# Mixing stage of an adaLN attention and expert block: transposes issued one tile ahead of projection and gate product

## The chip, the cores and the metric

One core of a Trainium2 chip runs the kernel. The metric is the device time of one execution in microseconds (us). Each time is told either as the median of plain runs or as that of one execution recorded by the hardware profiler. The engines are PE (TensorE, with PEld its weight loads), DVE (VectorE), ACT (ScalarE), POOL (GpSimd) and SP (SyncE, which here only requests transfers).

## What is computed

Inputs are x (2 x 2048 x 512, fp32), attention weights, and eight experts of which each token uses two. Cut to what matters:

```python
sa, ca, ga, sb, cb, gb = split(silu(c) @ wmod)          # ga, gb pushed away from zero
h = layernorm(x) * (1 + ca) + sa
x = x + ga * attention(h, Wq, Wk, Wv, Wo)               # causal, biased by sqrt of the distance
h = layernorm(x) * (1 + cb) + sb
scores = h @ gate_w.T + gate_b + bias                   # 8 experts
top_scores, top_idx = top_k(scores, 2)
comb = one_hot(top_idx) weighted by softmax(top_scores)
y = sum over experts of comb * (w2 @ silu(w1 @ h + b1) + b2)
return x + gb * y
```

The change touches only the stage that computes the attention's output projection, the residual x, the second layernorm and the scores with their two best experts. All of it is fp32.

## The kernel before

The program runs in stages, one after another, with all engines brought together in between: modulation, projections, attention (most of the time), then **mixing** (`mix_and_gate`), routing, and the experts. Mixing goes over 32 tiles of 128 tokens. In the words below P(k) is the projection of tile k (`project`, L875, four products of 128x512), T(k) its four transposes (`transposes`, L884) and G(k) its gate product (`gate`, L892, four products with 8 output columns); in the trace each fp32 product of P and G shows as two matmuls. Each engine follows a program of its own, in a fixed order, and waits at semaphores:

- **PE**: P(0) to P(6) first (LEAD is 7), and then for every tile l of a body of eight: T(l), P(l+7), G(l). P(k) needs its attention tile `g_ot` in SBUF and a free PSUM bank, which DVE's residual of tile k-4 frees (L878). T(k) needs the normalised tile `g_hn` of DVE (L886) and its PSUM bank, free once ACT has copied tile k-2 (L887). G(k) needs ACT's copy `g_ht` of tile k (L894).
- **DVE**: for each group of four tiles the residuals (`residual`, L931: projection plus x, and its statistics), then `ln.deviation` for the four together, which waits once for ACT's square root, and then for each of the four in turn `norm` of the new tile (L939, lines 121 and 126) and `choose` of the tile four earlier (L948: score, best two). `norm` of tile k waits until T(k-4) has read its buffer of `g_hn` and until that buffer's store to `h2_dram` has landed (L942, L943). `choose` waits for G (L952).
- **ACT**: `transposed` (L995) copies T(k) from PSUM to `g_ht`, then requests the store of x1 to `out`, then that of `g_hn` to `h2_dram`. The root of the next group stands behind the first tile of each group of four (L1012), so the copies of the group's other tiles, and their stores, come after it.
- **SP**: for each tile k (L849) the load of `g_ot`, which waits for P(k-8), and then that of x into `g_xt`, which waits until the store of x1 of tile k-8 has landed and `norm` of that tile has read it. The requests stand in one queue, so the load of `g_ot` for tile k+1 is requested only after that of x for tile k. After each eight tiles comes `fetch`, one 1408 KB slice of the experts' first weights (`w<-w_t` in the trace, L1589).

Of the kernel before, what the change touches and what calls it, by code (L numbers as in the profile page):

```python
# [790 lines left out]
def mix_and_gate(nc, x, o_dram, wo_t, gate_w_t, gate_b, gate_bias, ident, rows_bc, top_v, top_i, out, h2_dram,  # L791
# [5 lines left out]
    BODY = 2 * SUP  # L797
    with ExitStack() as ctx:
# [39 lines left out]
        with nc.Block() as block:  # L838

            @block.sync  # L840
            def _(sp):
                sp.dma_start(wo[:, 0:G, :], wo_t.rearrange("(g p) n -> p g n", p=P)).then_inc(wo_in, 16)
                sp.dma_start(wo[:, G:2 * G, :], wo_t.rearrange("(g p) n -> p g n", p=P)).then_inc(wo_in, 16)
                sp.dma_start(idn[:], ident).then_inc(const_in, 16)
                sp.dma_start(gw[:], gate_w_t.rearrange("(c p) e -> p c e", p=P)).then_inc(const_in, 16)
                sp.dma_start(gb[:, 0, :], gate_b.partition_broadcast(P)).then_inc(const_in, 16)
                sp.dma_start(gb[:, 1, :], gate_bias.partition_broadcast(P)).then_inc(const_in, 16)

                def load(n, l):  # L849

                    k = n * BODY + l

                    sp.wait_ge(proj_done, k + 1)
                    sp.dma_start(ot[:, l % RO, :, :],
                                 o_dram[bass.ds(n // 2 * G, G), bass.ds(n % 2 * BODY + l, 1), :, :]
                                 .rearrange("g o p t -> p (g o) t")).then_inc(o_in[l % RO], 16)

                    sp.wait_ge(x1_out[l % RX], (n + 1) * 16)
                    sp.wait_ge(norm_done, k + 1)
                    sp.dma_start(xt[:, l % RX, :], x[bass.ds(k * P, P), :]).then_inc(x_in[l % RX], 16)  # L860

                with sp.Fori(0, NT // BODY) as n:
                    for l in range(BODY):
                        load(n, l)
                    fetch(sp, n)

            @block.tensor
            def _(pe):
                pe.sem_inc(proj_done, RO)
                pe.sem_inc(tp_done, RH)  # L870
                pe.sem_inc(gate_done, RT)
                pe.wait_ge(const_in, 4 * 16)
                pe.wait_ge(wo_scaled, B * G)

                def project(n, l):  # L875
                    k = n * BODY + l
                    pe.wait_ge(o_in[l % RO], (n + 1) * 16)
                    pe.wait_ge(x1_done, k + 1)  # L878
                    for g in range(G):
                        w = wo[:, bass.ds(n // 2 * G + g, 1), :].rearrange("p o n -> p (o n)")  # L880
                        last = nc.tensor.matmul(pp[l % RP][:], ot[:, l % RO, g, :], w, start=(g == 0), stop=(g == G - 1))  # L881
                    last.then_inc(proj_done, 1)

                def transposes(n, l):  # L884
                    k = n * BODY + l
                    pe.wait_ge(h_done, k + 1)  # L886
                    pe.wait_ge(ht_done, k + 1)  # L887
                    for c in range(C):
                        last = nc.tensor.transpose(tp[l % RT][:, c, :], hn[:, l % RH, c * P:(c + 1) * P], idn[:])
                    last.then_inc(tp_done, 1)  # L890

                def gate(n, l):  # L892
                    k = n * BODY + l
                    pe.wait_ge(ht_done, RT + k + 1)  # L894
                    pe.wait_ge(score_done, k + 1)
                    for c in range(C):
                        last = nc.tensor.matmul(pg[l % 2][:, 0:E], ht[:, l % RT, c, :], gw[:, c, :],
                                                start=(c == 0), stop=(c == C - 1))
                    last.then_inc(gate_done, 1)

                def body(n, more):
                    for l in range(BODY):
                        transposes(n, l)
                        if l + LEAD < BODY:
                            project(n, l + LEAD)
                        elif more:
                            project(n + 1, l + LEAD - BODY)
                        gate(n, l)

                for l in range(LEAD):  # L910
                    project(0, l)
                with pe.Fori(0, NT // BODY - 1) as n:
                    body(n, True)
                body(NT // BODY - 1, False)

            @block.vector
# [740 lines left out]
```

## Time and profile before

| what | value |
|---|---|
| median of 3 runs | 2074.01 us (2072.56 to 2074.69) |
| the profiled execution | 2075.65 us |
| its span | 2073.9 us |
| PE busy over the span | 91% |
| DVE busy over the span | 73% |
| ACT busy over the span | 59% |
| mean granted clock of TensorE | 0.95 of full speed |

The profiled execution took 1.64 us more than the median, and 1.75 us of it lie outside its span. Mixing begins at about 1367 us of the span and its last score is chosen at about 1570 us. In the timelines a row is a run of instructions of the same line; its start is in microseconds from the span's start.

### The profile page before, as it was taken

The numbers are of one execution on the slowest core, as the hardware profiler recorded it, in microseconds if no ns is written. First come the engines' busy times: TensorE is split into PE (matmuls) and PEld (weight loads), VectorE is DVE, ScalarE is ACT, GpSimd is POOL, SyncE is SP. The second block draws the span as 40 slices with busy tenths as digits, with TensorE's granted clock in tenths as the row PEclk, the third lists the DMA queues.
The fourth block names the chain that finished last, engine by engine and source line by source line (L and its number), as shares of the span: only waits on it lengthen the run. The fifth ranks groups of instructions, "written<-read, shape, count | busy, mean of one in ns | idle before, by whom it ended". The sixth has DMA issues, their size and how long they took to land. (4 is left out here: it accounts for less than half of the span.)

```text
span 2073.9 us, 49163 instructions
## 1 busy us (share of the span) xinstructions
PE 1895.8 (91%) x17520; PEld 1366.2 (66%) x17521; DVE 1510.5 (73%) x3313; ACT 1219.2 (59%) x2287; POOL 301.5 (15%) x340
## 2 busy tenths in 40 slices
PE   2999699999999999999999999959884599999996
PEld 0555378888888888888888888835453355555553
DVE  3555188888888888888888888837775566666665
ACT  0222189999999999999999999901112422222221
POOL 0000000001010000000000000000000145444553
PEclk7999889999999999999999999979985699999998
DMA  7443512121121121211211211045767155555554
GB/s 274 144 151 132 157 31 68 32 53 48 50 52 51 30 71 30 71 30 50 50 50 31 69 40 40 9 162 180 225 200 236 36 93 92 94 92 91 92 94 61
DMA packets 119231, 184.64 MB, mean 89 GB/s; under 512 B 19469, under 2 KB 70669, under 8 KB 116249
## 3 DMA queue, kind: packets, MB, share of 16 engines
q1 hardware_dynamic: 78072, 97.48, 16.9%
q0 software_dynamic: 20224, 46.74, 11.9%
q10 hardware_dynamic: 20736, 37.76, 5.1%
q8 instruction: 126, 2.06, 0.4%
q14 instruction: 73, 0.59, 0.1%
HBM read 116.63 MB, written 65.30 MB: 88 GB/s over the span
## 5 line engine op out<-in xcount | busy, mean ns | idle before, releaser
L747 PE MATMUL a_t<-a_idn,a_xs 128*128 128x128 f32 x4352 | 630.6, 277 | 3.9 <-ACT a_pt L686 2.0
L670 ACT ACTIVATE a_xs<-a_xs,a_mn 128x1664 f32<-128x1664 f32 (+15 forms) x512 | 613.4, 1199 | 25.5 <-DVE a_mn L621 22.1
L621 DVE CUSTOM_DVE_ANT_0 a_xs<-a_s,a_dist 128x1024 f32<-128x1024 f32 (+7 forms) x512 | 497.7, 982 | 118.2 <-PE a_s L722 115.7
L747 PEld LDWEIGHTS a_t<-a_idn,a_xs 128*128 128x128 f32 x4352 | 494.9, 141 | 108.9 <-issue 49.0
L722 PE MATMUL a_s<-a_kp,a_qp 128*128 128x512 f32 (+3 forms) x1280 | 448.3, 416 | 23.8 <-DMA a_qp<-q_dram 18.2
L686 ACT ACTIVATE a_pt<-a_t 128x512 f32<-128x512 f32 x704 | 409.0, 595 | 83.9 <-PE a_t L747 78.8
L631 DVE COPY a_pt<-a_t 128x512 f32<-128x512 f32 x384 | 264.1, 688 | 58.1 <-PE a_t L747 56.0
L759 PE MATMUL a_o<-a_pt,v_all 128*32 128x128 f32 x8704 | 290.9, 275 | 0.0
L759 PEld LDWEIGHTS a_o<-a_pt,v_all 128*32 128x32 f32 x8704 | 221.9, 109 | 61.7 <-issue 47.0
L722 PEld LDWEIGHTS a_s<-a_kp,a_qp 128*128 128x128 f32 x1280 | 205.5, 193 | 42.6 <-DVE a_mn L621 21.5
L621 DVE CUSTOM_DVE_ANT_0 a_xs<-a_s,a_dist,a_mn 128x1024 f32<-128x1024 f32 (+7 forms) x256 | 206.9, 808 | 1.1 <-PE a_s L722 1.0
L587 POOL COPY a_recw<-a_rec 128x256 f32<-128x256 f32 x64 | 25.6, 401 | 1248.3 <-DVE a_rec L637 1248.3
L1387 PE MATMUL e_py<-w,e_hzt 128*128 x432 | 197.2, 592 | 0.7 <-ACT e_hzt L1425 0.7
L1369 PE MATMUL e_pz<-w,e_xtt 128*128 x576 | 183.1, 461 | 0.0
L1432 ACT ACTIVATE e_th<-e_z 128x352 f32<-128x352 f32 x72 | 35.7, 496 | 205.6 <-DVE e_z L1465 205.6
L881 PE MATMUL g_pp<-g_wo,g_ot 128*128 (+1 forms) x256 | 121.4, 623 | 32.5 <-DVE g_wo L925 23.6
L1521 POOL DMA_INDIRECT out<-e_ys,slot_row x72 | 115.1, 1598 | 203.8 <-DMA out<-e_ys,slot_row 184.9
L1387 PEld LDWEIGHTS e_py<-w,e_hzt 128*128 128x128 f32 x432 | 82.0, 190 | 84.8 <-issue 69.8
L1512 POOL DMA_INDIRECT e_xt<-h_dram,slot_token x72 | 92.0, 1278 | 297.1 <-PEq L1346 275.4
L1369 PEld LDWEIGHTS e_pz<-w,e_xtt 128*128 128x128 f32 x576 | 104.4, 191 | 46.0 <-issue 0.5
L422 PE MATMUL p_po<-p_ht,p_wq 128*128 128x512 f32 x256 | 117.6, 605 | 0.8 <-ACT p_ht L341 0.8
L1483 DVE SCALAR_TENSOR_TENSOR e_part<-e_yb,e_xt,rows_bc 128x512 f32<-128x512 f32 x144 | 102.0, 749 | 16.2 <-DVE e_yb L1477 16.2
(142 smaller groups left out, 1556.9 us busy)
## 6 DMA issues: line engine op xcount, KB each, us to landing
a_qp<-q_dram SPq DMA_DIRECT2D x256, 128.0 KB, 3.2
p_xt<-x SPq DMA_DIRECT2D x32, 256.0 KB, 3.2
q_dram<-p_hi ACTq DMA_DIRECT2D x32, 256.0 KB, 2.5
q_dram<-p_lo ACTq DMA_DIRECT2D x32, 256.0 KB, 2.8
a_kp<-k_dram SPq DMA_DIRECT2D x32, 256.0 KB, 5.9
o_dram<-a_os POOLq DMA_DIRECT2D x128, 64.0 KB, 1.8
g_ot<-o_dram SPq DMA_DIRECT2D x32, 256.0 KB, 3.5
g_xt<-x SPq DMA_DIRECT2D x32, 256.0 KB, 2.8
```

Of the source, the lines that this page charges most:

```text
L422: last = nc.tensor.matmul(po[bank][:], w, ht[:, u, c, :], start=(c == 0), stop=(c == C - 1))
L621: nc.vector.tensor_tensor_reduce(out=xs[:, n % XR, r, row:row + b - a], in0=sp_ps[hs % 2][:, 0:b - a], in1=dst[:, off + a:off + b], scale= ...
L631: nc.vector.tensor_copy(pt[:, s % PR, :], bank(n, b)[:]).then_inc(copied["D"], 1)
L670: nc.scalar.activation(xs[:, n % XR, r, a:b], xs[:, n % XR, r, a:b], ACT.Exp, scale=-1.0, bias=mn[:, n % XR, r, 1 + small:2 + small], accu ...
L686: nc.scalar.activation(pt[:, s % PR, :], bank(n, b)[:], ACT.Copy).then_inc(copied["A"], 1)
L722: last = nc.tensor.matmul(sp_ps[hs % 2][:, c - a:e - a], qp[:, pair.load % 2, r, h // 2, qb % 2 * P:(qb % 2 + 1) * P], kp[:, pair.u % 2, c ...
L747: last = nc.tensor.transpose(bank(n, b)[:, r * P:(r + 1) * P], xs[:, n % XR, r, b * P:(b + 1) * P], idn[:])
L759: last = nc.tensor.matmul(op[r * D:(r + 1) * D, small, :], v_all[:, pair.batch * NB + c, pair.group * D:(pair.group + 1) * D], pt[:, s % P ...
L881: last = nc.tensor.matmul(pp[l % RP][:], ot[:, l % RO, g, :], w, start=(g == 0), stop=(g == G - 1))
L1369: last = nc.tensor.matmul(pz[l % 2][:, 0:HF], xtt[:, l % 2, c, :], w1[:, c, bass.ds(e * HF, HF)], start=(c == 0), stop=(c == C - 1))
L1387: last = nc.tensor.matmul(py[l % 2][:], hzt[:, l % 2, c * P:(c + 1) * P], w2[:, c, bass.ds(e * DM, DM)], start=(c == 0), stop=(c == len(HC ...
L1521: pool.indirect_dma_start(out, bass.IndirectOffsetOnAxis(ap=slot_row[:, k:k + 1], axis=0), ys[:, k % RY, :], None, bounds_check=(NT + 1) * ...
```

## The change

PE's program in mixing issues T one tile earlier. T(0) comes after the seven leading projections; in the body the transposes of tile l+1 stand where those of tile l stood, ahead of P(l+7) and G(l). Programs of the other engines, buffers, and semaphore counts are as they were.

```diff
--- before.py
+++ after.py
@@ -900,7 +900,10 @@
 
                 def body(n, more):
                     for l in range(BODY):
-                        transposes(n, l)
+                        if l + 1 < BODY:
+                            transposes(n, l + 1)
+                        elif more:
+                            transposes(n + 1, 0)
                         if l + LEAD < BODY:
                             project(n, l + LEAD)
                         elif more:
@@ -909,6 +912,7 @@
 
                 for l in range(LEAD):
                     project(0, l)
+                transposes(0, 0)
                 with pe.Fori(0, NT // BODY - 1) as n:
                     body(n, True)
                 body(NT // BODY - 1, False)
```

PE in the loop's body, tiles 6 and 7 of the eight; g_tp0 and g_tp1 are the two PSUM buffers of the transposes (even and odd tiles), g_pp0 to g_pp3 those of the projections, g_pg0 and g_pg1 those of the gate products. Before:

```order
L889 MATMUL g_tp0<-g_idn,g_hn 128x128 x4
L878 REGISTER_ALU
L881 MATMUL g_pp1<-g_wo,g_ot 128x512 x4
L894 REGISTER_ALU
L897 MATMUL g_pg0<-g_gw,g_ht 128x8 x4
L889 MATMUL g_tp1<-g_idn,g_hn 128x128 x4
L878 REGISTER_ALU
L881 MATMUL g_pp2<-g_wo,g_ot 128x512 x4
L894 REGISTER_ALU
L897 MATMUL g_pg1<-g_gw,g_ht 128x8 x4
```

and now:

```order
L889 MATMUL g_tp1<-g_idn,g_hn 128x128 x4
L878 REGISTER_ALU
L881 MATMUL g_pp1<-g_wo,g_ot 128x512 x4
L894 REGISTER_ALU
L897 MATMUL g_pg0<-g_gw,g_ht 128x8 x4
L889 MATMUL g_tp0<-g_idn,g_hn 128x128 x4
L878 REGISTER_ALU
L881 MATMUL g_pp2<-g_wo,g_ot 128x512 x4
L894 REGISTER_ALU
L897 MATMUL g_pg1<-g_gw,g_ht 128x8 x4
```

The transposes ahead of a gate product used to be its own tile's (g_tp0, then g_pg0); now they are the next tile's (g_tp1, then g_pg0).

PE in the last body, around the last projection P(31) (g_pp3); before:

```order
L889 MATMUL g_tp0<-g_idn,g_hn 128x128 x4
L881 MATMUL g_pp3<-g_wo,g_ot 128x512 x4
L897 MATMUL g_pg0<-g_gw,g_ht 128x8 x4
L889 MATMUL g_tp1<-g_idn,g_hn 128x128 x4
L897 MATMUL g_pg1<-g_gw,g_ht 128x8 x4
L889 MATMUL g_tp0<-g_idn,g_hn 128x128 x4
L897 MATMUL g_pg0<-g_gw,g_ht 128x8 x4
```

and now:

```order
L889 MATMUL g_tp1<-g_idn,g_hn 128x128 x4
L881 MATMUL g_pp3<-g_wo,g_ot 128x512 x4
L897 MATMUL g_pg0<-g_gw,g_ht 128x8 x4
L889 MATMUL g_tp0<-g_idn,g_hn 128x128 x4
L897 MATMUL g_pg1<-g_gw,g_ht 128x8 x4
L889 MATMUL g_tp1<-g_idn,g_hn 128x128 x4
L897 MATMUL g_pg0<-g_gw,g_ht 128x8 x4
```

Behind the last projection, each gate product used to stand directly behind the transposes of its own tile; now the transposes of the next tile lie between the two, and the last two gate products stand side by side at the end.

## Rows read from the trace of the kernel before

**Rows 1.** Windows: span, us, busy us (count) by engine, TensorE clock, DMA share, GB/s

```profile
1407.50:1536.50 129.00, 119.41 (x482) 68.68 (x480) 91.39 (x292) 15.23 (x30) 0.00 (x0) 0.96 0.67 214
...
1447.00:1452.00 5.00, 5.00 (x25) 3.09 (x25) 4.00 (x12) 0.60 (x1) 0.00 (x0) 1.00 0.99 300
...
1462.00:1467.00 5.00, 5.00 (x24) 2.98 (x22) 1.54 (x8) 0.60 (x1) 0.00 (x0) 1.00 0.53 185
...
1550.00:1560.00 10.00, 7.94 (x36) 6.74 (x35) 6.57 (x29) 1.79 (x3) 0.00 (x0) 0.50 0.39 144
```

**Rows 2.** Timeline of PE, mixing: start us, duration us, work, [idle before <-releaser]

```profile
1412.21 0.63 PE L889 MATMUL g_tp<-g_idn,g_hn 128*128 128x128 f32 x4
1412.68 3.60 PE L881 MATMUL g_pp<-g_wo,g_ot 128*128 x8
...
1431.08 0.64 PE L889 MATMUL g_tp<-g_idn,g_hn 128*128 128x128 f32 x4
...
1436.72 0.63 PE L889 MATMUL g_tp<-g_idn,g_hn 128*128 128x128 f32 x4
```

**Rows 3.** Timeline of PE, waits for loads, and the last body's first transposes

```profile
1442.69 3.69 PE L881 MATMUL g_pp<-g_wo,g_ot 128*128 x8 [0.61 <-DMA g_ot<-o_dram]
...
1451.74 0.63 PE L889 MATMUL g_tp<-g_idn,g_hn 128*128 128x128 f32 x4
1456.11 6.15 PE L881 MATMUL g_pp<-g_wo,g_ot 128*128 x8 [3.73 <-DMA g_ot<-o_dram]
...
1462.91 0.64 PE L889 MATMUL g_tp<-g_idn,g_hn 128*128 128x128 f32 x4
...
1497.02 0.63 PE L889 MATMUL g_tp<-g_idn,g_hn 128*128 128x128 f32 x4
...
1507.25 0.63 PE L889 MATMUL g_tp<-g_idn,g_hn 128*128 128x128 f32 x4
...
1536.49 0.63 PE L889 MATMUL g_tp<-g_idn,g_hn 128*128 128x128 f32 x4
```

**Rows 4.** Timeline of SP: its DMA requests around the first expert-weight request

```profile
1446.10 0.33 SPq L860 DMA_DIRECT2D g_xt<-x  x1
...
1447.76 0.39 SPq L854 DMA_DIRECT2D g_ot<-o_dram  x1
```

**Rows 5.** Timeline of ACT: two stores of x1, and the last square root

```profile
1435.32 0.34 ACTq L1003 DMA_DIRECT2D out<-g_xt  x1
...
1442.25 0.34 ACTq L1003 DMA_DIRECT2D out<-g_xt  x1
...
1545.41 0.21 ACT L117 ACTIVATE g_std<-g_var 128x4 f32<-128x4 f32 x1 [7.65 <-DVE g_var L99]
```

**Rows 6.** Timeline of DVE: scoring tile 3, residual 8, norm 8, residual 28

```profile
1427.54 0.16 DVE L953 TENSOR_TENSOR g_score<-g_pg,g_gbs 128x8 f32<-128x8 f32 x1
...
1428.88 0.69 DVE L935 TENSOR_TENSOR g_xt<-g_pp,g_xt 128x512 f32<-128x512 f32 x1
...
1437.53 0.75 DVE L126 SCALAR_TENSOR_TENSOR g_hn<-g_hn,g_rstd,rows_bc 128x512 f32<-128x512 f32 x1
...
1539.22 0.69 DVE L935 TENSOR_TENSOR g_xt<-g_pp,g_xt 128x512 f32<-128x512 f32 x1
```

**Rows 7.** Waits in the mixing stage: who for whom, us, times, longest

```profile
DVE g_hn L121 <- DMA h_dram<-g_hn: 16.7, 11, 2.3
```

**Rows 8.** Timeline of PE, the tiles after the last projection

```profile
1541.20 0.64 PE L889 MATMUL g_tp<-g_idn,g_hn 128*128 128x128 f32 x4
1546.15 1.66 PE L897 MATMUL g_pg<-g_gw,g_ht 128*128 128x8 f32 x8 [4.31 <-ACT g_ht L1000]
...
1551.17 1.09 PE L889 MATMUL g_tp<-g_idn,g_hn 128*128 128x128 f32 x4
1552.95 1.87 PE L897 MATMUL g_pg<-g_gw,g_ht 128*128 128x8 f32 x8 [0.69 <-ACT g_ht L1000]
...
1566.98 1.87 PE L897 MATMUL g_pg<-g_gw,g_ht 128*128 128x8 f32 x8 [0.69 <-ACT g_ht L1000]
```

## The prediction

> **What bounds the kernel now.** I read the shares of the page first (PE busy 91% of the span), then windows over mixing, the only stage that the change touches, then PE's own timeline there, and from each gap of PE the queue that ends it. From 1407.5 to 1536.5 us PE is busy for 119.41 of 129.00 us at a mean clock of 0.96 [rows 1]: PE sets the pace, and what can be won lies in its gaps. Four tiles without a gap take 18.87 us, 4.717 each, of which the transposes take 0.47 [rows 2]. From T(1) at 1412.21 to T(24) at 1536.49 there are 23 tiles: 124.28 us, against 108.50 at that pace, so 15.78 us are gaps [rows 2, 3]. They are of three kinds.
>
> The large ones come twice, after tiles 9 and 17. T(9) starts at 1451.74, P(16) only at 1456.11 after 3.73 us of waiting for its attention tile; it then takes 6.15 us where others take 3.60, and T(10) starts at 1462.91 [rows 2, 3]. That is 11.17 - 4.72 = 6.45 us lost. The second, 1497.02 to 1507.25, loses 5.51 [rows 3]. Together 11.96 us. A small kind comes three times where ACT's copy stands behind the square root of the next group (the first, around G(5), costs 5.64 - 4.72 = 0.92 [rows 2]), and another three times where a load is late by about half a microsecond (the first ahead of P(14), 0.61 us idle [rows 3]). These six are the remaining 3.82 us.
>
> After the last projection the picture changes: PE idles 4.31 us at 1541.84, and the six tiles that follow take (1566.98 - 1546.15) / 6 = 3.47 us each, of which 0.69 are a wait for ACT to copy the very tile just transposed [rows 8]. The clock is 0.50 there, that is 1.2 GHz [rows 1].
>
> **The change part by part.** Nothing is added or removed: PE runs the same products and transposes, and no other engine's program changes. T moves up past one P and one G, 4.717 - 0.47 = 4.25 us. ACT's copy, and the stores of x1 and of the normalised tile that ACT requests behind it, move with it. SP and POOL issue nothing differently, but SP's requests wait for those stores.
>
> *1. The two large waits.* The load of P(16)'s tile is requested at 1447.76, 1.66 us behind the load of x for tile 15 at 1446.10, with the 1408 KB slice of expert weights between the two [rows 4]. The load of x for tile 15 waits for the store of x1 of tile 7, requested at 1442.25 [rows 5], behind T(7): 3.85 us. Now T(7) stands one tile earlier: it starts at 1436.72, less 0.92 for the gap that goes (part 2), plus 0.47 for the one extra T ahead, 1436.27, and ends 0.64 later. Before, T(7) started at 1436.72 + 4.72 = 1441.44, 0.81 ahead of the store's request, so this is now requested at about 1437.1, the load of x at 1440.95, and that of P(16)'s tile at 1442.6. From request to start of P(16) it took 8.35 us, since the DMA engines are busy 0.99 of the time there, at 300 GB/s [rows 1]. With the same 8.35 us the tile is there at 1450.95. P(16) would be due at 1451.74 + 0.47 - 0.92 - 0.87 (the small load wait at P(14): 1451.74 - 1441.44 less two tiles) + 0.47 = 1450.9, later by whatever waits are new. It is just in time. I take the whole 11.96 us as gained; what would be left if the load lands later is a rival.
>
> *2. Waits behind the square root.* ACT still does the root first, but the copy is needed one T later and DVE is earlier. I take the three as gone. They are about 1.4 of the 3.82 us.
>
> *3. The small load waits.* A chain remains that the change doesn't shorten: residual of tile 8 at 1428.88, store of x1 of tile 5 at 1435.32 (6.44, behind the root), P(14) at 1442.69 (7.37), then P and G, 4.25 and 0.1, and DVE's choice 1.34 [rows 3, 5, 6] before the next residual: 19.5 us for a group that PE does in 18.87. Today the large waits give this chain slack in every second group; now it can bind in all five groups from P(14) to P(30). Its price is at least 0.6 each. At most, the two further stores that now go out ahead of the load, 512 KB at 300 GB/s, delay it by 1.7 more, 2.3 each. I take 1.0, near the low end, since DMA is busy 0.67 on average [rows 1]. Five make 5.0 us (3.0 to 11.5), against 2.4 of the kind now. Parts 2 and 3 together: 3.82 before, 5.0 after, a loss of 1.2.
>
> *4. One extra T ahead of P(31)* puts the last projection 0.47 later.
>
> *5. The wait after the last projection.* It ends with the root at 1545.41 [rows 5], which comes from DVE's residuals 28 to 31, begun at 1539.22 [rows 6]. PE waits there still. DVE is late partly because it waits for stores of the normalised tile, 16.7 us in 11 waits, 1.5 each [rows 7]; with the stores earlier this wait goes, and DVE is then held only by G. I take 1.2 of the 1.5 us as gained (0 to 1.5).
>
> *6. The tail.* After G(25) there were six periods of T, wait and G. The six waits of 0.69 are now covered by the gate product of the tile before, 3.47 - 0.69 - 1.09 = 1.69 us long, and one of the six T (1.09) lies in the long wait ahead [rows 8]: 4.14 + 1.09 = 5.2 us. T and G together are then 2.78 us per tile. DVE needs one norm and one choice per tile there, 2 x 0.75 and 1.34 [rows 6], 2.8 for four of the tiles and less for the rest, so it is level with PE and could cost half a microsecond.
>
> Sum: 11.96 - 1.2 - 0.47 + 1.2 + 5.2 = 16.7 us. Routing and the experts start that much earlier and are as long as before. The profiled execution, 2075.65, would become 2058.9; the median shown, 1.64 lower, 2057.3.
>
> **The rivals.**
>
> *The clock comes back in the tail.* PE has no gaps there any more. For: after the wait at P(16) the clock was 1.00 again in 1462 to 1467 us, with PE busy without a gap [rows 1]. Against: the tail holds only transposes and gate products with 8 columns, and 7.94 us of work in 10 didn't lift it [rows 1]. If it comes back, PE's work halves and DVE, with five choices of about 1.1 to 1.3 us behind its last norm, sets the end; I get some 4 us more, 20.7 in all: 2053.3. On this the Trainium skill, "TensorE: Matmul & The Clock Gate", pulls both ways: "What's actually happening" says that activity is what releases the throttle, which would give 2053.3, and "Part 4: PE-mode transpose" says that transposes don't count as busy in the same way, which leaves 2057.3. No row here separates transposes from the rest.
>
> *Loads are still late.* The DMA engines are full around the weight slice [rows 1], and P(16) has no slack in my working. If the waits at P(16) and P(24) shrink by half only, 6 us of the gain go; if part 3's chain sits at its upper end, 6.5. Either gives about 10 us of gain, 2064; both at once leave 4, 2070.
>
> *It does nothing that can be measured.* If T(7) no longer sets the store's time, because the root on ACT does in every case, the large waits stay whole and only the tail's 5.2 us are left, less part 4 and new small waits: about 3, 2071. Against it: the store of tile 5, the first behind that root, went out at 1435.32, 6.9 us ahead of tile 7's [rows 5].
>
> *Slower.* T(k+1) now stands ahead of P and G and waits for the norm of tile k+1. At the seven group borders this norm is fresh: for tile 8 it ends at 1438.28 [rows 6], and T(8) is due at 1441.0 where it used to start a tile ahead of T(9), at 1447.02 [rows 3]. The slack falls from 8.7 us to 2.7. If DVE's norm came 5.7 us later than now, each border would cost 3 us, and P and G stand behind it, so nothing hides that: 7 x 3 = 21 us against 16.7 gained, 2078. It decides from 2.4 us per border on. Nothing in the rows makes DVE later; its store waits get shorter.
>
> **How the numbers follow.** Forecast 0.52; clock back 0.10; loads late 0.30; nothing measurable 0.05; slower 0.03. The likeliest gives 2057.3. The range runs from 2051.5 (clock back with part 3 at its low end and some more) to 2066.0 (loads late at both ends of their middle), and leaves out less than 2 in 10. A measurement of this kernel tells some 0.2%, 4 us, from no change. Faster by more than that are the forecast, the clock and nearly all of the late loads: 0.92. Within it 0.05, slower 0.03.
>
> **What would show it right or wrong.** In the profile after: P(16) and P(24) without a wait of over 1 us and at 3.6 us each (part 1); no wait of G behind the root (2); five waits of about 1 us at P(14), P(18) and so on (3); DVE's waits for stores of the normalised tile near nothing, and residual 28 about 1.5 us after the last body's first T instead of 2.73 (5); a period of 2.8 us in the tail at a clock of 0.50 (6). If the waits at P(16) stay above 2 us, part 1's transfer time was wrong; if T waits for DVE, the slower rival has set in.

## The result and the profile after

The changed kernel takes 2058.20 us (median of 4 runs, 2057.88 to 2059.00), the kernel before 2074.35 (4 runs, 2072.56 to 2076.88). The ratio is 0.9922 with a 95% interval of 0.9905 to 0.9939: 16.15 us, or 0.8%, faster, with a 95% interval of 13 to 20 us. The profiled execution took 2057.88 us with a span of 2056.1 us.

The same views as before, now of the changed kernel (the programs of DVE and ACT stand four lines lower in it, and in the experiments line numbers shift by a few as well). First the window over mixing up to the last projection, which answers to the first row of [rows 1]:

```profile
1407.50:1525.00 117.50, 112.37 (x466) 65.26 (x466) 91.39 (x292) 15.51 (x31) 0.00 (x0) 1.00 0.73 240
```

PE is busy for 112.37 of 117.50 us, and the granted clock is 1.00, where it was 0.96. PE's timeline, which answers to [rows 2, 3]: the first row is the transposes ahead of P(8) and G(1), the last that ahead of P(31).

```profile
1411.58 0.63 PE L889 MATMUL g_tp<-g_idn,g_hn 128*128 128x128 f32 x4
...
1439.88 0.63 PE L889 MATMUL g_tp<-g_idn,g_hn 128*128 128x128 f32 x4
1441.95 3.69 PE L881 MATMUL g_pp<-g_wo,g_ot 128*128 x8 [1.44 <-DMA g_ot<-o_dram]
...
1451.01 0.63 PE L889 MATMUL g_tp<-g_idn,g_hn 128*128 128x128 f32 x4
1451.48 3.60 PE L881 MATMUL g_pp<-g_wo,g_ot 128*128 x8
...
1527.03 0.63 PE L889 MATMUL g_tp<-g_idn,g_hn 128*128 128x128 f32 x4
```

The 23 tiles now take 1527.03 - 1411.58 = 115.45 us, against 124.28 before; at 4.717 us a tile 6.95 us are gaps, against 15.78. The gaps that are left lie at P(14), P(22) and P(30), 1.7 us each with 1.4 us of idle time in them, at P(18) and P(26), 0.53 and 0.68 us, and at G(9) and G(17), 0.36 and 0.33 us. P(16), at 1451.48, follows its transposes at once and takes 3.60 us: the wait of 3.73 us and the slow products behind it are gone, and P(24) is the same. P(14), at 1441.95, waits 1.44 us; it waited 0.61.

ACT and SP around it, which answer to [rows 5] and [rows 4]. L117 is the square root, L1007 a store of x1, L860 a load of x, L854 one of an attention tile and L1593 a slice of expert weights:

```profile
1433.39 0.20 ACT L117 ACTIVATE g_std<-g_var 128x4 f32<-128x4 f32 x1 [11.11 <-DVE g_var L99]
...
1433.70 0.34 ACTq L1007 DMA_DIRECT2D out<-g_xt  x1
...
1436.06 0.34 ACTq L1007 DMA_DIRECT2D out<-g_xt  x1
...
1440.79 0.34 ACTq L1007 DMA_DIRECT2D out<-g_xt  x1
```

```profile
1439.96 0.33 SPq L860 DMA_DIRECT2D g_xt<-x  x1
1440.52 0.35 SPq L1593 DMA_DIRECT2D w<-w_t  x1
1441.63 0.38 SPq L854 DMA_DIRECT2D g_ot<-o_dram  x1
```

The store of x1 of tile 7 is requested at 1436.06, ahead of tile 8's at 1440.79; before it stood at 1442.25. The load of P(16)'s tile is requested at 1441.63, where it was 1447.76.

DVE's residuals of tiles 8 and 28, which answer to two of [rows 6], and PE's tail, which answers to [rows 8]:

```profile
1427.26 0.69 DVE L939 TENSOR_TENSOR g_xt<-g_pp,g_xt 128x512 f32<-128x512 f32 x1
...
1528.59 0.69 DVE L939 TENSOR_TENSOR g_xt<-g_pp,g_xt 128x512 f32<-128x512 f32 x1
```

```profile
1531.74 0.63 PE L889 MATMUL g_tp<-g_idn,g_hn 128*128 128x128 f32 x4
1535.53 1.88 PE L897 MATMUL g_pg<-g_gw,g_ht 128*128 128x8 f32 x8 [3.15 <-ACT g_ht L1004]
1537.26 1.09 PE L889 MATMUL g_tp<-g_idn,g_hn 128*128 128x128 f32 x4
1538.15 1.72 PE L897 MATMUL g_pg<-g_gw,g_ht 128*128 128x8 f32 x8
1539.71 1.09 PE L889 MATMUL g_tp<-g_idn,g_hn 128*128 128x128 f32 x4
...
1547.96 3.42 PE L897 MATMUL g_pg<-g_gw,g_ht 128*128 128x8 f32 x16
```

From G(26) on nothing in the tail waits any more; a tile takes 1539.71 - 1537.26 = 2.45 us. Before it was 3.47 as a mean of six, and 3.51 where every tile waited.

### The profile page after: what moved, and what is told of

It is laid out like the page before. It is cut to its first block and busy times, and to the rows that moved or that the text cites. A ratio compares the mean times of both kernels' runs of the same rounds, so it can differ in the third digit from the quotient of the medians.

```text
span 2056.1 us, 49160 instructions
## 1 busy us (share of the span) xinstructions
PE 1888.4 (92%) x17520; PEld 1366.7 (66%) x17521; DVE 1510.9 (73%) x3313; ACT 1219.3 (59%) x2287; POOL 303.0 (15%) x340
```

## The experiments

Times of each batch are compared with the kernel before on the same chip; its median there is given, since it differs by up to 3 us between chips. The changed kernel was timed in another batch than its variants, so a difference between two of them is rougher than one against the kernel before; where it matters, the traces of the mixing stage are compared as well, from the first transposes to the end of G(31). That stretch is 161.3 us in the kernel before and 144.9 in the changed one.

**Is the tail's gain a thing of its own?** The kernel before with only this, in the loop's last body:

```diff
-                        transposes(n, l)
+                        if more or l < 2:
+                            transposes(n, l)
+                        if not more and l >= 1 and l + 1 < BODY:
+                            transposes(n, l + 1)
```

> The kernel before, with the transposes one tile ahead only behind the last projection; up to there PE's order is the old one. Theory (part 6 of the prediction): the gate products of the tail no longer wait for ACT's copy; the two traces put the tail from G(25) to the end of G(31) at 22.70 us before and 15.85 after, so this alone gives 6.85 us: 2067.5 us. By the prediction's own figure it is 5.2: 2069.1. Rival: the tail's gain exists only with DVE's earlier residuals of the last group, then DVE's norms of tiles 28 to 31 hold PE here and less than 3 us are left: above 2071.4. The two large waits for loads stay, 6.45 and 5.51 us.

Measured: 2067.43 us against 2074.23, ratio 0.9960 (0.9945 to 0.9974), 6.8 us. This is near the 6.85 us of the traces, but the interval, 5.4 to 11.4 us, only just leaves out the prediction's 5.2. The trace of this run settles it; the first and the last gate products of its tail:

```profile
1546.41 1.72 PE L897 MATMUL g_pg<-g_gw,g_ht 128*128 128x8 f32 x8 [3.41 <-ACT g_ht L1003]
...
1558.73 3.42 PE L897 MATMUL g_pg<-g_gw,g_ht 128*128 128x8 f32 x16
```

From G(25) to the end of G(31) it is 15.74 us, where it was 22.70, though the large waits in the loop are all still there (3.21 us at P(16), 3.50 at P(24)). The tail needs nothing of what happens in the loop.

**And the loop's?** The changed kernel, with each gate product of the tail behind its own transposes again:

```diff
-                        if l + 1 < BODY:
-                            transposes(n, l + 1)
-                        elif more:
-                            transposes(n + 1, 0)
+                        if more or l == 0:
+                            if l + 1 < BODY:
+                                transposes(n, l + 1)
+                            else:
+                                transposes(n + 1, 0)
+                        elif l > 1:
+                            transposes(n, l)
```

> The changed kernel, but behind the last projection each gate product stands directly behind its own transposes again. Theory: the loop's part of the gain stays (8.4 us up to P(31), and 1.2 at the wait that follows) and the tail's 6.85 us go: 2058.2 + 6.85 = 2065.0 us, with six waits of 0.69 us for ACT in the tail. Rival, that the two parts are not additive because DVE is then later or earlier at the end: more than 2 us away from 2065.0.

Measured: 2064.37 us against 2074.23, ratio 0.9945 (0.9928 to 0.9962), 9.9 us. The two parts sum to 16.7, against 16.15 for both at once: within the intervals they are additive. Its tail, on PE, shows the old pattern:

```profile
1536.88 1.09 PE L889 MATMUL g_tp<-g_idn,g_hn 128*128 128x128 f32 x4
1538.66 1.87 PE L897 MATMUL g_pg<-g_gw,g_ht 128*128 128x8 f32 x8 [0.69 <-ACT g_ht L1007]
1540.38 1.09 PE L889 MATMUL g_tp<-g_idn,g_hn 128*128 128x128 f32 x4
```

From transposes to gate product it is 1.78 us, of which 0.69 are the wait; in the changed kernel it is 1538.15 - 1537.26 = 0.89. So covering the wait gave back 0.89 there, not 0.69, and over the whole tile 3.50 - 2.45 = 1.05.

**Did P(16) wait because its load stood behind the slice in SP's queue?** The kernel before, with each slice requested behind the next body's first attention tile instead of ahead of it, and the first slice last of all; PE untouched:

```diff
+                    if l == 0 and behind:
+                        fetch(sp, n)
 ...
-                    fetch(sp, n)
+                        load(n, l, True)
+                fetch(sp, 0)
```

> The kernel before, with PE's order untouched; SP requests each slice of expert weights behind the attention tile's load of the next body instead of ahead of it (the first slice comes last of all). Theory: P(16) and P(24) waited because their load stood behind the 1408 KB slice in one queue; it is now requested at about 1446.7 and there 4.4 us later, before it is due at 1452.2. The large waits (11.96 us) go, the small load waits grow to the changed kernel's: 8 to 10 us of gain, 2064 to 2066. Rival: the DMA engines are simply full, whatever the order, and the load takes about 8 us anywhere near a slice; then half of the wait or more stays and the gain is below 5: above 2069.

Measured: 2070.79 us against 2074.23, ratio 0.9987 (0.9975 to 0.9999): some 3 us (0 to 5), far less than the theory's 8 to 10 and in the range that the rival gave. PE's timeline, and then those of ACT (its store of x1 of tile 8) and SP, show why:

```profile
1449.22 0.63 PE L893 MATMUL g_tp<-g_idn,g_hn 128*128 128x128 f32 x4
...
1457.39 5.39 PE L885 MATMUL g_pp<-g_wo,g_ot 128*128 x8 [1.67 <-DMA g_ot<-o_dram]
```

```profile
1445.42 0.34 ACTq L1007 DMA_DIRECT2D out<-g_xt  x1
```

```profile
1444.42 0.39 SPq L854 DMA_DIRECT2D g_ot<-o_dram  x1
1445.04 0.35 SPq L1593 DMA_DIRECT2D w<-w_t  x1
1453.06 0.33 SPq L862 DMA_DIRECT2D g_xt<-x  x1
1453.71 0.39 SPq L854 DMA_DIRECT2D g_ot<-o_dram  x1
```

The load is requested at 1444.42, ahead of the slice, and P(16), right behind the transposes at 1449.22, doesn't wait. So a load that goes out ahead of the slice is in time, and the rival's reason, about 8 us for any load near a slice, isn't borne out. But P(17) waits, for 1.67 us, and its products then take 5.39 us; at P(25) it is 1.90 us and 5.39. G(9) and G(17) wait as well, 0.88 and 0.87 us, for ACT's copy behind the root. P(17)'s load is requested at 1453.71, behind the load of x for tile 16 at 1453.06; that one waits for the store of x1 of tile 8, which ACT had requested at 1445.42 and which needed some 7.6 us beside the slice. Reordering one queue only handed the wait to the next tile. The store has to pass the slice as the load had to, and T stands ahead of every store.

**What do the slices cost altogether?** Their four requests moved to the routing stage, in the kernel before (e5), in the changed one (e6), and in e4 below (e7):

```diff
-                    fetch(sp, n)
 ...
+                for k in range(C):
+                    sp.dma_start(w1[:, k:k + 1, :], w1_t[k * P:(k + 1) * P, :].unsqueeze(1)).then_inc(w_in, 16)
                 sp.dma_start(b1_bc[:], b1.partition_broadcast(P)).then_inc(w_in, 16)
```

> The kernel before, with the four 1408 KB slices of expert weights requested in the routing stage, ahead of the other expert weights, instead of in mixing. There the DMA engines have idle time of some 25 us ahead of the experts' start, and 5.6 MB at the 430 GB/s of that stage take 13 us, so routing and experts should not change. Theory: the waits of P(16) and P(24), and e3's at P(17) and P(25), come from the slice filling the DMA engines while the store of x1 and the next load stand in line. Without slices no load waits over 1 us are left at the body borders, though T is not ahead: 11.96 us go, about 1 us of small load waits per group may come: 2074.2 - 9 = 2065 us. Rival: the late store alone is the cause (T behind P and G): P(16) and P(24) still wait 2 us or more, above 2069.

Measured: 2065.63 us against 2071.49, ratio 0.9969 (0.9959 to 0.9979), 5.9 us, where 9 were expected. Both large waits are gone with PE's order untouched, so the slice is a necessary part of their cause. The step that e3 pointed to shrinks with them: from the store of x1 of tile 8 to the load of x for tile 16 it is 1450.38 - 1447.08 = 3.3 us here, against 7.6 beside a slice in e3. But the small ones now come in every group of four tiles. Three rows of PE: P(16) without a wait, then G(9) waiting for ACT's copy and P(18) for its load:

```profile
1451.35 3.60 PE L880 MATMUL g_pp<-g_wo,g_ot 128*128 x8
1455.91 1.06 PE L896 MATMUL g_pg<-g_gw,g_ht 128*128 128x8 f32 x8 [0.96 <-ACT g_ht L999]
...
1463.05 3.69 PE L880 MATMUL g_pp<-g_wo,g_ot 128*128 x8 [0.87 <-DMA g_ot<-o_dram]
```

From T(1) at 1411.29 to T(24) at 1529.13 the 23 tiles take 117.84 us: gaps of 9.3 us, against 15.8 before and 6.95 in the changed kernel. This fits the chain of part 3 of the prediction, which expected it once the large waits are gone; here they are gone with T where it was.

> The changed kernel, with the slices moved to routing in the same way. Theory: the change has already removed what the slices cost, but for the 0.27 and 0.43 us ahead of P(18) and P(26); the waits of 1.4 us at P(14), P(22) and P(30) come from the stores held behind the root and stay: 0 to 2 us, 2057 us. Rival: the 1.4 us waits are DMA congestion too and go: 4 to 5 us, 2053.5.

Measured: 2056.16 us against 2071.49, ratio 0.9927 (0.9906 to 0.9948), the same as the changed kernel's 0.9922. Without slices P(14) still waits 1.41 us and P(30) 1.43; P(22) waits 0.62 instead of 1.42. One thing is worse: P(14)'s products take 5.39 us behind that wait, at a granted clock of 0.50 from 1444 to 1446 us. The waits that are left are mostly not the slices' doing.

**Are they the root's?** The changed kernel, with ACT's square root behind the third copy of a group instead of the first:

```diff
-                            if j == 0 and (u == 0 or more):
+                            if j == 2 and (u == 0 or more):
```

> The changed kernel, with ACT's square root of the next group behind the third copy of each group of four instead of the first. Theory (part 3): the remaining load waits come from stores of x1 that ACT holds back behind the root; tile 5's goes out 7 us earlier, the 6.95 us of gaps from P(14) to P(30) go, and of the 3.15 us that G(25) waits behind the last root some 1 to 2 go: 2058.2 - 8 = 2050 us. Rival one: DVE (18.75 us of work per group of four against PE's 18.87) sets the pace then, and not more than half of it comes: 2054. Rival two: the copy of the third tile delays the root and so DVE, slower than 2058.2.

Measured: 2050.27 us against 2074.23, ratio 0.9883 (0.9866 to 0.9899), 24.0 us faster than the kernel before and by the medians 8 faster than the changed one, which ran in another batch. In the changed kernel ACT stood idle at the root for 11.11 us, until 1433.39, though T(5) was done at 1426.37 and its copy stood behind the root. ACT's stores of x1 of tiles 5 and 6, and the root:

```profile
1425.45 0.34 ACTq L1007 DMA_DIRECT2D out<-g_xt  x1
...
1430.17 0.34 ACTq L1007 DMA_DIRECT2D out<-g_xt  x1
...
1432.30 0.21 ACT L117 ACTIVATE g_std<-g_var 128x4 f32<-128x4 f32 x1 [1.68 <-DVE g_var L99]
```

The store of tile 5 goes out at 1425.45, where it was 1433.70 (7.2 us earlier, counted from the first transposes of each run), and the root comes at 1432.30, counted in the same way no later than in the changed kernel. On PE:

```profile
1410.48 0.63 PE L889 MATMUL g_tp<-g_idn,g_hn 128*128 128x128 f32 x4
...
1488.06 3.69 PE L881 MATMUL g_pp<-g_wo,g_ot 128*128 x8 [1.47 <-DMA g_ot<-o_dram]
...
1520.70 0.63 PE L889 MATMUL g_tp<-g_idn,g_hn 128*128 128x128 f32 x4
...
1531.50 1.85 PE L897 MATMUL g_pg<-g_gw,g_ht 128*128 128x8 f32 x8 [4.16 <-DVE g_score L957]
```

The 23 tiles take 110.22 us, 5.2 less than in the changed kernel, with one wait left, at P(24). But G(26) now waits 4.16 us at the last group, because DVE, busy with residuals 28 to 31, hasn't read the scores of tile 24 and so hasn't freed their PSUM bank. In the changed kernel G(25) waited 3.15 at that place. From the last body's first transposes to the end of G(31) both kernels take 24.3 us, so the 1 to 2 us that were expected there did not come. All of mixing takes 139.6 us against 144.9: 5.3 us are what the traces show for the root. The rest of the 8 lies outside mixing (1.1 us ahead of it, 2.3 behind it in the profiled executions), where nothing was changed and where the traces of other versions with the same program differ by up to 3 us from the changed kernel's, so I don't count it.

> The changed kernel with the root behind the third copy (as in e4) and the slices in routing. The trace of e4 has one load wait left, 1.47 us at P(24), right behind a slice. Theory: that one goes and nothing else changes: 2050.3 - 1.5 = 2048.8 us. Rival: the expert stage starts later for the moved slices, slower than 2050.3.

Measured: 2050.80 us against 2071.49, ratio 0.9895 (0.9874 to 0.9916), not to be told from e4. The wait at P(24) is gone and no tile of the loop waits at all (108.48 us for 23 tiles), but G(26) waits 5.30 us instead of 4.16. It waits for DVE's scoring, as in e4. So no version tried is faster than e4, and the slices can stay where they are.

**Would moving the root alone have done?** The kernel before with `j == 1`:

> The kernel before (T not ahead) with the root behind the second copy of each group; behind the third it would hold DVE up, since T(6) ends only after the root is wanted. Question: is moving the root alone as good as the change? Theory: no. The copy of tile 5 and its store of x1 go out some 3 us earlier, so the three waits behind the root (1.4 us) and the small load waits (2.4 us) go, but the store of tile 7, and with it the large waits at P(16) and P(24), hangs on T(7) and stays: 2074 - 4 = 2070 us. Rival: the early stores of tiles 5 and 6 pull the whole chain of loads forward, tile 7's too, and the large waits shrink by more than half: below 2066.

Measured: 2068.37 us against 2074.54, ratio 0.9970 (0.9958 to 0.9981), 6 us: between theory and rival, nearer the theory. Up to the last group no small wait is left, but the two large ones are:

```profile
1451.33 5.39 PE L881 MATMUL g_pp<-g_wo,g_ot 128*128 x8 [3.03 <-DMA g_ot<-o_dram]
...
1493.85 6.33 PE L881 MATMUL g_pp<-g_wo,g_ot 128*128 x8 [2.83 <-DMA g_ot<-o_dram]
```

They are 3.03 and 2.83 us, down from 3.73 and 3.56, and the slow products behind them stay. Counted from each run's first transposes, the store of tile 5 is 3.4 us earlier than in the kernel before, but those of tiles 6 and 7 only 0.9, which is the gap at G(5) that has gone: they hang on T(6) and T(7). That the root can go one copy further back only with T ahead is argued in the expectation; no run put it there without.

**How near is the slower rival?** The changed kernel with T two tiles ahead:

```diff
-                        if l + 1 < BODY:
-                            transposes(n, l + 1)
+                        if l + 2 < BODY:
+                            transposes(n, l + 2)
                         elif more:
-                            transposes(n + 1, 0)
+                            transposes(n + 1, l + 2 - BODY)
 ...
                 transposes(0, 0)
+                transposes(0, 1)
```

> The changed kernel with the transposes two tiles ahead of projection and gate product. Tests the slower rival: at one tile ahead the fresh norm of each group's first tile (8, 12, ...) is ready 3 to 4 us before its transposes are due; at two ahead they are due 4.7 us earlier, so PE must wait at up to seven borders for DVE, about 1 to 2 us each, with P and G standing behind. Theory: 7 x 1.2 = 8 us slower than the changed kernel, less the small load waits that this hides: 2058.2 + 4 = 2062 to 2066 us. Rival: DVE is held by PE through its wait for G, so the norms are not later and PE's waits merely take the place of the load waits: within 2 us of 2058.2.

Measured: 2082.58 us against 2071.49, ratio 1.0051 (1.0036 to 1.0067): 11 us slower than the kernel before, where the changed one is 16 faster. The mechanism isn't the one that I had named. PE's waits, and one of them with the projection behind it:

```profile
PE g_tp L889 <- ACT g_ht L1005: 22.0, 7, 4.1
```

```profile
1438.91 1.01 PE L889 MATMUL g_tp<-g_idn,g_hn 128*128 128x128 f32 x4 [3.69 <-ACT g_ht L1005]
1439.72 4.94 PE L881 MATMUL g_pp<-g_wo,g_ot 128*128 x8
```

PE waits for ACT, not for DVE: T(7) needs the PSUM bank of T(5), whose copy stands behind the root. Five of the seven waits are near 4 us, and slow projections follow them (4.94 us here, 6.16 at the next). The same in e9, with the root behind the third copy:

> Two tiles ahead (as e8) with ACT's root behind the third copy (as e4). In the trace of e8 the wait at each border was not for DVE's norm but for ACT's copy held behind the root, 22.0 us in 7 waits, with the clock down after most of them. Theory: the root is what made e8 slow; those seven waits go, and what is left is DVE's fresh norm of tiles 8, 12, ..., due 4.7 us earlier than in e4, where it was ready some 1 to 3 us ahead: waits of 2 to 3.5 us at seven borders, 2050.3 + 14 to 24 = 2064 to 2074 us. Rival: with the root moved DVE is early enough and two ahead costs nothing, 2050 to 2053. Rival two: still above 2080, then the root was not the cause.

Measured: 2063.02 us against 2074.54, ratio 0.9941 (0.9921 to 0.9962). Against the kernel before on its own chip e8 was 11.1 us slower and e9 is 11.5 faster, so some 20 to 23 us of e8's time were the root's. What is left is the wait that I had named, for DVE's fresh norm:

```profile
1437.85 0.66 PE L889 MATMUL g_tp<-g_idn,g_hn 128*128 128x128 f32 x4 [1.41 <-DVE g_hn L126]
...
1460.39 0.66 PE L889 MATMUL g_tp<-g_idn,g_hn 128*128 128x128 f32 x4 [1.81 <-DVE g_hn L126]
...
1542.14 1.12 PE L889 MATMUL g_tp<-g_idn,g_hn 128*128 128x128 f32 x4 [4.46 <-DVE g_hn L126]
```

There are six such waits of over a microsecond (five of 1.4 to 1.8, one of 4.46 at the last group), and e9 is 13 us slower than e4 by the medians (9.8 in the traces of mixing). The last of the six stands where e4 waits 4.16 us too, so the other five are what is new. So the slower rival's mechanism exists, but a tile further ahead than this change goes, and in the changed kernel the root would have bound first: T(7) starts at 1435.16, 1.0 us behind the end of the copy that frees its bank.

**What keeps the clock down in the tail?** The changed kernel with two products of 512 columns behind each gate product of the tail, whose result nothing reads:

```diff
+                        if not more and l >= 1:
+                            pe.wait_ge(x1_done, RP + NT)
+                            for g in range(2):
+                                nc.tensor.matmul(pp[0][:], ot[:, 0, g, :], wo[:, g, :], start=True, stop=True)
```

> The changed kernel with two extra products of 128x512 columns (result never read) behind each gate product of the tail, seven times. The tail has run at 1.2 GHz though PE is busy without a gap. Theory: what keeps the clock down is that transposes and gate products of 8 columns move little through the array; with wide products the granted clock returns to 1.00 inside the tail. Extra work 7 x 0.86 us = 6 us, less what the doubled clock gives back on 2.45 us per tile: 2058 + 1 to 4 = 2059 to 2062. Rival: the clock stays at 0.50 whatever PE does there, then the extra work costs 7 x 1.7 = 12 us: 2070.

Measured: 2065.30 us against 2074.54, ratio 0.9955 (0.9936 to 0.9973), 7 us more than the changed kernel. Windows in the tail, first of this kernel, then of the changed one (the third number from the end is the granted clock):

```profile
1535.00:1540.00 5.00, 5.00 (x19) 2.75 (x18) 4.26 (x17) 0.60 (x1) 0.00 (x0) 0.75 0.44 162
1540.00:1545.00 5.00, 5.00 (x31) 3.46 (x30) 3.15 (x15) 1.19 (x2) 0.00 (x0) 1.00 0.39 147
```

```profile
1540.00:1545.00 5.00, 5.00 (x26) 5.00 (x25) 4.28 (x18) 1.19 (x2) 0.00 (x0) 0.50 0.58 217
```

Both have PE busy for 5.00 of 5.00 us; with the wide products the clock is 1.00, that is 2.4 GHz, without them 0.50. Transposes, gate product and the extra work on PE:

```profile
1543.77 0.60 PE L889 MATMUL g_tp<-g_idn,g_hn 128*128 128x128 f32 x4
1544.21 0.96 PE L897 MATMUL g_pg<-g_gw,g_ht 128*128 128x8 f32 x8
1545.02 1.96 PE L915 MATMUL g_pp<-g_wo,g_ot 128*128 128x512 f32 x4
1546.82 0.60 PE L889 MATMUL g_tp<-g_idn,g_hn 128*128 128x128 f32 x4
```

The transposes and the gate product of a tile take 1545.02 - 1543.77 = 1.25 us here and 2.45 in the changed kernel, so the clock gave back 1.2 us a tile. The two extra products cost 1546.82 - 1545.02 = 1.80 a tile: my 0.86 was wrong by a factor of two, since four such products take 3.44 in the loop. The first pair, behind G(25), started at 1534.31, took 3.36 us and had a granted clock of 0.50 from 1535 to 1537; from 1539 on it was 1.00. From G(25) to the end of mixing it is 22.4 us against 15.85: the seven pairs make 14.3, so the clock gave back 7.7, and the 6.6 us between agree with the 7 measured. The products changed both the width and the kind of PE's work; which of them the clock answers to, this run doesn't separate.

## Why the prediction was right

Forecast 2057.3 us, measured 2058.2; a gain of 16.7 against 16.15. Part by part, from the two traces:

| part | predicted, us | measured, us |
|---|---|---|
| 1. the two large waits for loads | 11.96 | 11.96, none left |
| 2 and 3. small gaps, 3.82 before | 5.0 left: -1.2 | 6.95 left: -3.1 |
| 4. one extra T ahead of P(31) | -0.47 | -0.43 |
| 5. the wait after the last projection | 1.2 | 1.2 |
| 6. the tail | 5.2 | 6.85 |

The parts measured sum to 16.4 us. The two profiled executions differ by 17.8, of which 1.1 lie ahead of mixing's first transposes and 0.3 behind mixing, outside the change; the medians differ by 16.15.

**Part 1** held in its steps: the store of tile 7 was predicted 5.2 us earlier and came 6.2 earlier relative to the span, 5.1 if both are counted from their first transposes (1406.46 and 1407.53). The load was requested at 1441.63 and had landed by 1451.48, when P(16) was due; with the 8.35 us that I took it would have landed at 1449.98. P(16) was due later than in my working, since P(14) now waits longer, so there was some slack. Without the slices (e5) the same two waits vanish with T where it was; with T ahead they vanish with the slices in place. Each is enough, so the waits needed both. e3 corrects one point: I argued with the load behind the slice, but a store beside it is held for 7.6 us too.

**Parts 2 and 3** are the term of the sum that came out too small. The chain is right: from the residual of tile 8 to the store of tile 5 it is 6.44 us as before, and e4 shows that breaking it there removes all but one of the waits. Its second piece, from that store to P(14), took 1441.95 - 1433.70 = 8.25 us, 0.9 more than the 7.37 of before. I took 0.4 for that. All of the 0.9 lies behind the request of the load, 5.37 us from there to P(14) against 4.49; two more stores are now requested ahead of it, as I had said, but no run varies them alone. From residual 8 to residual 28 the five groups took 20.27 us each; PE's 18.87 and my 1.0 would be 19.9. Also, the copies behind the root aren't wholly free of G: G(9) and G(17) still start late, by 0.36 and 0.33 us. Idle before the five projections is 4.98 us in sum, but each wait costs more than its idle time (1.44 us idle cost 1.70 at P(14)), and that I left out.

**Part 5**: residual 28 starts 1528.59 - 1527.03 = 1.56 us behind the last body's first T, 2.73 before, predicted 1.5. DVE's waits for stores of the normalised tile, 16.7 us before, don't appear in the changed kernel's list of waits.

**Part 6** is mis-sized the other way. I subtracted the wait and kept the durations of work that had waited. e2 and the changed kernel differ in nothing else there: 3.50 and 2.45 us a tile, both at a clock of 0.50. A gate product that waited took 1.87 us, one that didn't 1.72, and the transposes overlap it further at its start (0.89 us from one to the other, where 1.78 - 0.69 leaves 1.09) and at its end (1.56 against 1.72). The two misses, of 1.95 us (small gaps) and 1.65 us (tail), cancelled; the near hit of the sum is partly luck.

**The rivals.** The clock did not come back (0.50 in the tail), and in e11 it did, with wide products added. The Trainium skill's "TensorE: Matmul & The Clock Gate" says in "What's actually happening" that activity releases the throttle; if activity is read as PE being busy, 5.00 of 5.00 us at a clock of 0.50 goes against it. The trace agrees with its "Part 4: PE-mode transpose", by which transposes don't count as busy in the same way, in that they don't lift the clock; but here gate products of 8 columns were in the mix too, and which of the two it was no run separates. The late loads did not happen at P(16) and P(24); at P(14), P(22) and P(30) the waits more than doubled, which is the miss of part 3. The slower rival did not set in: norm of tile 8 ended at 1436.65 and T(8) started at 1439.88, 3.2 us of slack where I had 2.7. One tile further ahead ACT's copy bound first (e8), and with the root moved DVE's norm did (e9), but with waits of 1.4 to 1.8 us at five places and not my 3 us at seven.

## What to carry to other kernels

A gap of the busiest engine at a load is often the end of a chain through three queues: here transposes, ACT's store behind them, the load that reuses the buffer, and the next load behind that one in the same queue. Moving an operation ahead on the engine that has no spare time cost 0.43 us here, and paid at the far end of such a chain; one tile further was a loss of 11 us against the kernel before. Then look at what else holds the same chain: the same stores stood behind a square root at which their engine sat waiting for its input, worth another 5 us in mixing. When a wait inside a stream of short matmuls is covered, expect more back than the wait itself.

## What the runs showed of the hardware

- A wait costs a stream of short products more than its idle time: 0.69 us of idle cost 0.89 from the transposes to the gate product, and 3.50 against 2.45 us per tile in all (at 1.2 GHz). At 2.4 GHz, 0.61 us of idle ahead of P(14) cost 0.87 in the kernel before, and 1.44 us cost 1.70 in the changed one.
- PE can be busy for all of a stretch and still be at 1.2 GHz: 1540 to 1545 us of the changed kernel, with transposes and products of 8 columns. With two products of 512 columns added per tile it was at 2.4 GHz there (e11).
- The length of one wait didn't tell the clock behind it. In e3 a wait of 1.67 us, and in e6 one of 1.41 us, was followed by a granted clock of 0.50 and a projection of 5.39 us instead of 3.60, while in the changed kernel the clock stayed at 1.00 behind one of 1.44 us and the projection took 3.69. Ahead of the tail the kernel before was idle for 4.31 us [rows 8] at a granted clock of 1.00 up to 1546 us; it read 0.55 from 1546 to 1550, once PE worked again.
- A transfer beside the 1408 KB slice took longer: from the request of a store of x1 to the load that waits for it, it was 7.6 us in e3 and 3.3 in e5, where no slice is under way.
